# First attention layer: the product of scores and row side on ScalarE instead of VectorE

### Which function is being tuned?

```python
q = (hidden_states @ Wq.T)...; k = (hidden_states @ Wk.T)...; v = ...   # B=2, S=1024, 32 heads of 32, 8 kv heads
qr, kr = apply_rope(q, cos, sin), apply_rope(k, cos, sin)
draft = jnp.einsum('bhqd,bhkd->bhqk', qr, kr)
draft = draft + jnp.where(causal_future, neg, 0.0)
_, draft_indices = jax.lax.top_k(draft, 128)          # each query keeps its 128 highest keys
mask = mask.at[b_idx, h_idx, s_idx, draft_indices].set(0.0)
mask = jnp.where(causal_future[None, None, :, :], neg, mask)
attn = jax.nn.softmax(draft_scores / np.sqrt(HD) + mask, axis=-1)
out = jnp.einsum('bhqk,bhkd->bhqd', attn, v)
```

### What was edited?

`turn` moves from VectorE to ScalarE, as a copy with a scale for each row. Columns 0 to 3 of a pair stand behind the pair's fourth count and ahead of the maxima copies and the first count of the next pair; columns 4 to 7 stand behind the next pair's first count. VectorE's `sides` moves ahead of the next pair's statistics and gives the signs free by a semaphore; `mask` waits for the turned columns. VectorE's order had turned columns 0 and 1 ahead of the next pair's first threshold, columns 2 and 3 behind it, and 4 to 7 ahead of their mask.

```diff
+            def turn(K, x0, x1):
+                act.wait_ge(a["sides"], K + 1)
+                for x, (j, i, h) in list(enumerate(columns(K)))[x0:x1]:
+                    where, n = span_of(K, j, h)
+                    act.activation(a_D[:, where], a_S[:, K % 2, where], ACT.Copy,
+                                   scale=a_sigma[:, K % 2, x:x + 1]).then_inc(a["turned"], 1)
+
...
                         if K < K1:
                             count(K, k)
+                        if k == 0 and K0 < K <= K1:
+                            turn(K - 1, 4, 8)
                         if k == (2, 3)[K % 4 < 2] and more:
                             made(more[0])
...
                     if len(more) > 1:
                         made(more[1])
+                    if K < K1:
+                        turn(K, 0, 4)
                     if K + 1 < K1:
                         maxima(K + 1)
...
                 step(dve.tensor_scalar(above, e, 0.0, 2.0, ALU.is_gt, ALU.mult))
-                step(dve.tensor_scalar(sigma, above, -1.0, 1.0, ALU.mult, ALU.add))
+                dve.tensor_scalar(sigma, above, -1.0, 1.0, ALU.mult, ALU.add).then_inc(a["sides"], 1)
+                dve.wait_ge(a["sides"], K + 1)
                 ch.mark(dve.tensor_tensor(a_neg[:, K % 2, 0:w], e, sigma, ALU.mult))
                 step(dve.tensor_tensor(a_L[:, 0:w, 0], t, sigma, ALU.mult))
 
-            def turn(K, x0, x1):
-                for x, (j, i, h) in list(enumerate(columns(K)))[x0:x1]:
-                    where, n = span_of(K, j, h)
-                    ch.mark(dve.tensor_scalar(a_D[:, where], a_S[:, K % 2, where], a_sigma[:, K % 2, x:x + 1], None, ALU.mult))
-
             def mask(K, x0, x1):
                 ch.reached(dve)
+                dve.wait_ge(a["turned"], counted_before(K) // 4 + min(x1, len(columns(K))))
...
                     if held:
-                        turn(K - 1, 2, 4)
                         mask(K - 1, 0, 4)
                         top(K - 1, 0, 2)
                     first_step(K)
...
                     if held:
-                        turn(K - 1, 4, 8)
                         mask(K - 1, 4, 8)
...
                     if K + 1 < K1:
                         scores_out(K + 1)
+                    sides(K)
+                    if K + 1 < K1:
                         statistics(K + 1)
-                    sides(K)
-                    turn(K, 0, 2)
-                    if K + 1 < K1:
                         first_threshold(K + 1)
                 K = K1 - 1
                 finalize(K - 2)
-                turn(K, 2, 8)
                 mask(K, 0, 8)
```

More of the change, by code:

```diff
@@ L544, in build @@
             "good", "u_ready", "nm_ready", "pv_full", "pv_free", "ot_ready", "stats", "pool", "high", "low_q", "low_k",
-            "o_full", "o_free", "wo", "w", "chain")}
+            "o_full", "o_free", "wo", "w", "chain", "sides", "turned")}
         a.update(xl=dma["wo"], xo=dma["xo"], out=dma["st"], ot_in=dma["xl"], roped=[sem(f"A_roped{m}") for m in range(2)],
```

### What did one profiled run look like?

The page is one execution under the profiler, slowest core; times in us unless marked ns, Lnnn a source line. Parts: engine busy times, 40 slices in busy tenths (PEclk is TensorE's granted clock), DMA queues, the critical chain, the costliest instruction groups (busy, mean ns, idle before and its releaser), DMA issues. The chain is left out here.

```text
span 6118.1 us, 77390 instructions
## 1 busy us (share of the span) xinstructions
PE 4578.6 (75%) x28836; PEld 2581.7 (42%) x28836; DVE 4078.3 (67%) x9293; ACT 2495.0 (41%) x5579; POOL 983.7 (16%) x725
## 2 busy tenths in 40 slices
PE   5614766666585667766666799589997989997998
PEld 2302333333342333433333355355654555653354
DVE  5989888888825988888888221567765367764123
ACT  3614666666703666666667000123333023333000
POOL 1101101111001111011110000244332144431000
PEclk8656666666696666666666899789999989999999
DMA  1000000000021000000000400200002100003201
GB/s 48 8 1 8 10 4 9 10 9 4 32 82 42 8 10 9 9 5 9 9 4 32 138 38 0 103 20 28 20 28 93 62 20 28 20 25 116 92 0 55
DMA packets 99583, 190.60 MB, mean 31 GB/s; under 512 B 8691, under 2 KB 58483, under 8 KB 98165
## 3 DMA queue, kind: packets, MB, share of 16 engines
q1 hardware_dynamic: 99188, 185.49, 8.7%
HBM read 135.13 MB, written 50.33 MB: 30 GB/s over the span
## 5 line engine op out<-in xcount | busy, mean ns | idle before, releaser
L918 ACT ACTIVATE junk<-a_arena 128x1024 bf16<-128x1024 f32 (+6 forms) x1792 | 1458.3, 816 | 383.8 <-DVE a_arena L1070 350.1
L742 PE MATMUL bank<-KS,QS 96*128 96x512 f32 (+2 forms) x704 | 343.6, 571 | 541.8 <-DVE a_arena L1010 266.9
L784 PE MATMUL bank<-QS,KS 97*128 97x512 f32 x576 | 403.9, 701 | 294.3 <-ACT a_arena L926 294.3
L926 ACT ACTIVATE a_arena<-bank 128x512 f32<-128x512 f32 x576 | 327.7, 591 | 606.3 <-PE bank L789 518.1
L1801 DVE TENSOR_REDUCE b_arena<-bank 128x1 f32<-128x512 f32 (+3 forms) x768 | 400.6, 554 | 260.4 <-PE bank L1491 146.3
L1688 ACT ACTIVATE b_arena<-bank 128x512 f32<-128x512 f32 (+3 forms) x768 | 339.8, 491 | 481.3 <-PE bank L1519 268.1
L1264 POOL TENSOR_TENSOR a_arena<-a_arena,halves 128x4 f32<-128x4 f32 (+1 forms) x64 | 117.9, 1841 | 2499.1 <-DVE a_arena L1028 2499.1
L809 PE MATMUL bank<-a_arena 128*32 128x128 f32 x4608 | 335.5, 403 | 238.4 <-DVE a_arena L1152 236.1
L1883 POOL CAST QK_B<-b_arena 32x1024 fp32r<-32x1024 f32 x256 | 418.3, 1634 | 559.8 <-DVE b_arena L1784 525.1
L241 PE MATMUL bank<-f_all 128*128 128x512 f32 x1024 | 483.2, 594 | 0.0
L1010 DVE TENSOR_SCALAR_CACHE_REDUCE a_arena<-bank 128x1024 f32<-128x1024 f32 (+6 forms) x448 | 356.4, 823 | 112.0 <-PE bank L743 82.5
(11 more groups left out here) (231 smaller groups left out, 8609.1 us busy)
## 6 DMA issues: line engine op xcount, KB each, us to landing
b_arena<-in_b_w SPq DMA_DIRECT2D x48, 512.0 KB, 3.2
a_arena<-n_L_attn_a_hidden_states SPq DMA_DIRECT2D x32, 512.0 KB, 3.6
f_all<-x SPq DMA_DIRECT2D x32, 512.0 KB, 12.2
b_arena<-x SPq DMA_DIRECT2D x32, 512.0 KB, 4.2
f_all<-in_f_w SPq DMA_DIRECT2D x8, 1184.0 KB, 10.7
a_arena<-in_a_wq SPq DMA_DIRECT2D x16, 512.0 KB, 3.4
ot<-a_arena SPq DMA_DIRECT2D x128, 64.0 KB, 1.7
a_arena<-in_a_wo SPq DMA_DIRECT2D x16, 512.0 KB, 6.9
```

The costliest lines, as they stand in the source:

```text
L742: pe.matmul(dst[:, c:c + w], q, keys[:, c:c + w], start=True, stop=(c + w < n))
L784: pe.matmul(dst.rearrange("p (h n) -> p h n", h=HG), a_KS[0:97, par, kt * P:kt * P + P], a_QS[0:97, par, :, i * P:i * P + P], start=True, ...
L918: act.activation(a_junk[:, m % 2, 0:n], a_S[:, K % 2, where], ACT.Sign, bias=a_t[:, K % 2, k, x:x + 1], scale=-1.0, accum_out=a_acc[:, K % ...
```

### How fast was the old version?

| | |
|---|---|
| time, median of 3 runs | 6128.2 us (6125.04 to 6138.61) |
| profiled execution | 6119.94 us, span 6118.1 us |
| mean granted clock of TensorE | 0.792 of full speed |
| VectorE busy, 2100 to 3600 us | 1140.08 of 1500 us |
| ScalarE busy, 2100 to 3600 us | 840.93 of 1500 us |

### What was predicted before the run?

ScalarE's counts and VectorE's masking were taken to set the pace by turns, some 45 us a pair. Four pairs sum to -2.5 + 0 + 0.8 + 0.3 = -1.4 us, times 16 groups, -22 us: 6106 us, range 6045 to 6175.

### Did it help?

New time over old: 1.0051, so slower.

The changed kernel took 6162.24 us (6159.63 to 6163.38), against 6128.2 us before: ratio 1.0051, 95% interval 1.0039 to 1.0063. It is slower by 0.5%, where 6106 us was forecast. The mean granted clock of TensorE was 0.795 of full speed, 0.792 before, so a lower clock is not the reason.

The account below looks back on a forecast made before the run.

Parts of the forecast that it names:

- the slower case: The outcome that the changed kernel is slower than before: chance 0.33, against 0.45 faster and 0.22 within 0.2%.
- The exposed power ends near zero: Ahead of the first threshold: 1.4 us of turning goes, VectorE waits for GpSimd's power instead, 1.0 to 2 us; near zero gain.
- The work taken off VectorE: First attention layer: 448 multiplications leave VectorE, 0.55 us each at the median, about 3.6 us in a pair of eight columns.
- The cost of a turn on ScalarE: ScalarE's added work: about 1.05 us for each 1024 elements, some 5.2 us a pair.
- The pair with the query rotation gains 2.5 us: ScalarE waited 4.45 us for the threshold there and can take the turns: gain 2.5 us.
- The pair behind the four-column pair: Pair without rotation work: ScalarE already later by 1.94 us, the delay taken back in the exponentials, change 0.
- The four-column pair loses 0.8 us: One of the other two pairs of four: an estimated loss of 0.8 us.
- The pair with the key rotation loses 0.3 us: The other of the remaining two pairs of four: an estimated loss of 0.3 us.
- The first count is put off by 0.7 to 1.9 us: First half on ScalarE: falls partly into its 2.47 us wait ahead of the maxima copy, yet delays the next first count.
- The way to the other side: ScalarE paces three pairs of four, each losing about 1.5 us, the fourth gaining 1 us: 3.5 us times 16, 6184 us.

### Why was the prediction wrong?

It forecast 6106 us, a gain of 22 us; measured were 6162 us, a loss of 34. The range to 6175 us held the time, and the slower case was given 0.33.

The main cause: the change took 220 us of busy time off VectorE, but VectorE then stood in new waits for 258 us. 100 us of them were for the power on GpSimd (the square root of each column's variance, which the first threshold needs), which the change had uncovered; 141 us for ScalarE (115 more for the counts, 26 for the turned columns), which now had 310 us more to do in the same chain; and 17 us for TensorE's flag, the sign that every row has found its threshold, which VectorE reads before it copies out the next scores. What the parts cost is shown by runs of their own. With nothing but the new order (the signs ahead of the next pair's statistics, no turn ahead of the first threshold), all turns still on VectorE, the kernel took 6237 us, 1.8% more than before: there the uncovered power, 102 us of wait, costs 109 us. With columns 0 to 3 on ScalarE as well it took 6140 us, 0.15% above before: moving the first half is worth 1.6%, and the uncovered power eats all of it. With columns 4 to 7 moved on top of that, the changed kernel, 0.36% was lost again. The same second half moved in the old order, with the power still hidden, gave 6120 us, no difference from before that can be told (ratio 0.9993, interval to 1.0002): it gains nothing there either.

The layer's pairs come in fours: one of four columns, the one behind it, one beside which the query rotation for the next four heads runs, and one with the key rotation. The times below are means over the pairs of a kind, from the end of one first threshold to the end of the next. For four pairs the forecast was 1.4 us less, and they took 2.2 us more. Of this miss of 3.6 us, the later first thresholds make 1.9 us, the four-column pair 1.5, the key rotation 0.4 and the smaller gain beside the query rotation 0.3; the pair behind the four-column pair gave 0.5 back. This says where in VectorE's order the time stands, not what a repair of each would give back.

Point by point:

- **"The exposed power ends near zero." Wrong, the largest miss.** The 1.4 us of turning ahead of the first threshold was written off against a power between 1.0 and 2 us. The 1.0 us was the least duration in the trace, and it belongs to the pairs with four columns; with eight it takes 1.64 us beside an idle VectorE, and VectorE's idle time there is 1.75 us. In all 64 pairs that is 102 us. The 1.4 us was the longest case too: the two turns that hid the power took 1.42, 1.28, 1.15 and 1.02 us in the four kinds of pair. So the time from the end of the scores to the first threshold, which was to stay the same, became 0.34 to 0.63 us longer, 30 us over 16 groups of four pairs.
- **The work taken off VectorE, 3.6 us a pair of eight: near.** Its busy time fell by 3.44 us for the mean pair. The forecast's own figures do not give 3.6, though: eight times the 0.55 us named is 4.4, as neighbouring operations overlap and the median counts them in full.
- **The cost of a turn on ScalarE: right, but not by its own price.** Some 5.2 us a pair was forecast; the turns took 5.20 us for the mean pair, 5.5 for eight columns and 4.25 for four. The price named, 1.05 us for each 1024 elements, would have given 4.7 us for the 4608 elements of eight columns: a narrow turn costs more per element (0.49 us for 256). VectorE had done a 1024-wide turn in 0.71 us, ScalarE needs 1.06. The Trainium skill, page "Perfetto Trace Analysis", section "Optimizing Scalar/DVE Operations", says that VectorE is the faster of the two where it has a performance mode for an operation, and that moving work to ScalarE may still make sense when VectorE is saturated; the durations agree, and whether it is worth it was decided by the waits.
- **The pair with the query rotation gains 2.5 us: right in mechanism, too large.** It gained 1.54 us (45.97 to 44.44). VectorE sets the pace there, so the two turns behind the threshold came off nearly in full up to the end of the next scores (2.2 us by then), and the late threshold took 0.6 us back.
- **The pair behind the four-column pair: 0 forecast, 0.02 measured.** The delay of its counts was taken back in the exponentials and in waits, as said; a further 0.5 us gained there paid for the late threshold, which the forecast did not have.
- **The four-column pair loses 0.8 us: wrong, it lost 2.71.** It carries the widest turns behind its first count, four of 512, in 2.54 us. Its second count ended late and VectorE waited 2.50 us for it, where it had not waited before. That alone moved the third threshold of the search by 1.1 us. Another 1.2 us came by a way the sum did not have: the exponentials of the pair two back stand behind the turn, TensorE waits for them, and it makes the flag and the next scores only after six blocks. VectorE's wait for the flag in this kind of pair went from 3.02 to 4.13 us; with the second half left on VectorE it was 2.60 us, with the second half alone moved 4.20 us. TensorE's wait for the exponentials, over the whole layer, moved alike: 294 us before, 434 after, 246 and 431 in these two runs. The rest, 0.4 us, is the late threshold.
- **The pair with the key rotation loses 0.3 us: wrong, 1.04.** Its first count started 2.4 us later, measured from the threshold, since the turn stood behind an exponential and a projection copy that come late, and its second count another 1.8 us; VectorE had some 3.5 us of other work to cover it, not enough for all.
- **The first count is put off by 0.7 to 1.9 us: right in two kinds of pair, short in one.** From the end of the scores it moved by 0.5 us with four columns, 1.7 behind them, 0.7 with the query rotation and 3.0 with the key rotation.
- **The way to the other side, ScalarE as the pacer in three pairs of four with 1.5 us lost in each, was right in kind.** Three of four pairs have a wait for the second count after the change. The three lost 2.71, 0.02 and 1.04 us and the fourth gained 1.54: 2.2 us for four pairs, 36 us for 16 groups. That way's time, 6184 us, lay outside the range that was given.

Two runs show how much of the changed kernel's time hangs on each engine. With 171 us of its exponentials left out the kernel took 6120 us, 42 us less; how much of that came through the counts and how much through TensorE is not shown. With the power taken twice, 100 us more wait for GpSimd, it took 6206 us, 44 us more: more than half of a further VectorE hole disappears in waits for ScalarE. So in three of the four kinds of pair both chains, VectorE's through its holes and ScalarE's through the counts, are near the end, and in this kernel freeing one engine by loading the other moves little.

What stays open is what the changed kernel would take with the power hidden and the threshold as early. Two columns of mask ahead of the threshold hid most of the power, but made the threshold late, and the kernel took 6187 us; that doesn't answer it.

### What carries over to other kernels?

Before work is taken off an engine, look at what it hides: an instruction that waits for nothing today because 1.4 us of other work stands in front of it will wait once that work is gone. Where that engine alone sets the pace, the wait stands at full price (102 us of it cost 109 us); where another engine is late as well, at less (100 us more cost 44 us). Take the duration of the other engine's operation from the form that runs there (four or eight columns), not from the least or the mean of all. And when two engines answer each other several times in a loop, put a moved piece of work where its new engine waits for the other, as the first half here; between a count and what feeds a third engine, as the second half here, it delays both.

### What was unexpected of the hardware?

The power on GpSimd depended on what VectorE did beside it. Its median over the 64 pairs, 48 of them with 128x8 elements, was 1.64 us with VectorE idle, 1.99 us where VectorE turned columns (the kernel before), and 2.47 us where VectorE masked. By kind of pair the lengthening follows the duration of one VectorE operation, though two stood beside the power: for eight columns, from 1.64 us, it took 2.14, 2.05 and 1.90 us beside turns of 0.75, 0.68 and 0.61 us, and 2.67 and 2.54 us beside masks of 1.28 and 1.15 us; for four columns, from 1.00 us, 1.29 us beside turns of 0.55 and 1.64 us beside masks of 0.88 us. Each time it is one operation less some 0.25 to 0.35 us. The power had started 0.7 us ahead of the turns, and 0.1 us behind the first mask. The other way round, the last operation of a first threshold took 0.17 us in most pairs and 0.90 us beside a cast on GpSimd:

```profile
922.38 2.48 POOL L1256 CAST QS<-a_arena 32x1024 fp32r<-32x1024 f32 x2 [0.16 <-POOL a_arena L1264]
922.53 0.90 DVE L1040 TENSOR_TENSOR a_arena<-a_arena 128x8 f32<-128x8 f32 x1
```

The Trainium skill, page "SBUF — State Buffer", section "Who interferes with whom", says that GpSimd shares a port pair with VectorE, that VectorE instructions in a 2-port mode and, against a GpSimd instruction that reads, those with two SBUF inputs contend for it, and that one of the two blocks wholly. Both directions fit this: the mask and the threshold's operation have two inputs, and the turn (one fp32 column of 1024 in 0.71 us) may be in such a mode; no run here separates the port from other reasons.

A copy with a scale for each row took as long on ScalarE as the Sign count of the same width: 1.14 us for 1024 elements in both. Start to start the count took 1.13 us, with its 0.19 us for reading the sum; four copies of 1024 in a row took 4.25 us, 1.04 us from start to start, (4.25 - 1.14) / 3. The reading of the sum costs 0.09 us, as the rest of it overlaps.
